# A graph network on one core: another order around the feed-forward, and a third bank for mask units

### What is the reference?

```python
# layer l of three, per graph
si = x @ attn_w[l, :d];  sj = x @ attn_w[l, d:]
scores = si[:, :, None] + sj[:, None, :] + attn_b[l]
scores = where(scores >= 0, scores, 0.2 * scores)
attn = softmax(where(mask, scores, -inf), axis=-1)
h = layernorm(x + attn @ x, g1[l], beta1[l])
x = layernorm(h + gelu(h @ W1[l] + b1[l]) @ W2[l] + b2[l], g2[l], beta2[l])
# the last layer
Wh = h @ W
e = leaky_relu((Wh @ a1)[:, :, None] + (Wh @ a2)[:, None, :])
out = elu(softmax(where(adj == 0, -1e9, e)) @ Wh)
# x + layers(relu(layernorm(x))) around either part
```

### Which lines change?

It moves the third gelu (n = 2) of a feed-forward ahead of the last pair of first normalisations, puts the first half of the eighth aggregation ahead of the first two hidden products, takes all four residuals of the first half at n = 8 in place of two at 8 and two at 9, rearranges the seventh step (k = 6) and the tables of the two steps that follow it, and lets the mask units of 15 steps go round three banks of PSUM in place of two.

```diff
-MAX_F8 = {4: (0,), 5: (1, 2), 6: (3,), 7: (4, 5), 8: (6,), 9: (7,)}
-MAX_G6 = {2: (0,), 3: (1, 2), 4: (3, 4), 5: (5, 6), 6: (7,)}
-SHIFT_G6 = {5: (0, 1), 6: (2, 3), END: (4, 5, 6, 7)}
-UNITS_G6 = {6: (0, 1), 7: (2, 3), END: (4, 5, 6, 7)}
+MAX_F8 = {5: (0, 1), 6: (2, 3), 7: (4, 5), 8: (6,), 9: (7,)}
+MAX_G6 = {2: (0,), 3: (1, 2, 3), 4: (4,), 5: (5, 6), 6: (7,)}
+SHIFT_G6 = {4: (0, 1), 5: (2, 3), END: (4, 5, 6, 7)}
+UNITS_G6 = {7: (0, 1), END: (2, 3, 4, 5, 6, 7)}
...
     if q == 8:
-        return dict(col=None, ct=0, s1=2, sj=4, r2=3, row=MAX_F8, units=UNITS_FE, shift=SHIFT_FE)
+        return dict(col=None, ct=1, s1=3, sj=5, r2=4, row=MAX_F8, units=UNITS_FE, shift=SHIFT_FE)
...
+def three_banks(q):
+    return q > 0 and q not in CARRY and not is_gat(q - 1) and q - 1 not in GAT_AT
 def score_bank(q, u):
...
+    if three_banks(q):
+        return ("R0", "R1", "TH")[u % 3]
     return ("R0", "R1")[u % 2]
# ScalarE, ffn_step
                 for n in range(NF):
-                    gelu(k, n)
+                    if n != 2 or k in GAT_FFN_LATE:
+                        gelu(k, n)
                     if n == 1:
                         ht_high(k, 2)
+                        if k not in GAT_FFN_LATE:
+                            gelu(k, 2)
                         normalise_pair(LN1, k, 3)
# ScalarE, gat_step
-                    if half and tabs["s1"] < t and tabs["s1"] == t - 1:
+                    if half and k != 6 and tabs["s1"] < t and tabs["s1"] == t - 1:
                         r2_copy(k + 1)
                     elu(g, t)
                     for u in carried(k).get(t, ()):
                         exps(k, u)
+                    if k == 6 and t == 2:
+                        r2_copy(k + 1)
# VectorE, tile_scores
                 if k == 6:
-                    tiles = {5: (4,), 6: (5,), 7: (6, 7)}.get(at, ())
+                    tiles = {END: (4, 5, 6, 7)}.get(at, ())
# VectorE, ffn_step
                     if n == 8:
-                        residual2(k, 0)
-                        residual2(k, 1)
-                    if n == 9:
-                        residual2(k, 2)
-                        residual2(k, 3)
+                        for t in range(HT):
+                            residual2(k, t)
# VectorE, gat_step
-                    early_units = k in HALF_CARRY and t != 2
+                    early_units = (k == 6 and t == 2) or (k in HALF_CARRY and t != 2)
...
+                if k == 6:
+                    finish(k)
+                    tile_scores(k, END)
+                    early_columns(k)
+                    return
                 early_columns(k)
                 finish(k)
# TensorE, unit
+                elif three_banks(q):
+                    if u >= 3:
+                        pe.wait_ge(x_done, 16 * q + u - 2)
                 elif u >= 2:
...
# TensorE, ffn_step
                     if t == NT - 1:
+                        aggregate(k, t, range(HT))
                         hidden(k, 0)
                         hidden(k, 1)
-                    aggregate(k, t)
+                        aggregate(k, t, range(HT, NT))
+                    else:
+                        aggregate(k, t)
```

### What does the profiler show before the change?

How to read it: one execution, slowest core, us unless ns; L and a number is a source line. 1 busy time by engine, 2 the same in 40 slices (tenths; PEclk the granted TensorE clock), 3 DMA queues, 4 the chain that set the end, 5 groups by cost and what they waited for, 6 DMA issues and landing times.

```text
span 2557.2 us, 41683 instructions
## 1 busy us (share of the span) xinstructions
PE 2299.9 (90%) x14721; PEld 1726.5 (68%) x14721; DVE 1839.7 (72%) x4915; ACT 1579.6 (62%) x2426; POOL 1274.2 (50%) x2199
## 2 busy tenths in 40 slices
PE   5899999997899998999989999899997999999977
PEld 4566666766666766766767767667675677677666
DVE  7676678567677776776877768768677677666775
ACT  5466566655566665665756657565666657666654
POOL 4455455653275453654446533655545456546621
PEclk9999999998999999999999999999999999999998
DMA  6212021101120112100211102111031010001000
GB/s 220 101 42 87 9 87 42 59 1 50 60 89 5 38 50 91 59 18 25 83 59 59 42 3 89 54 54 42 33 109 44 15 42 9 14 29 26 20 23 25
DMA packets 66222, 128.57 MB, mean 50 GB/s; under 512 B 12985, under 2 KB 53213, under 8 KB 62942
## 3 DMA queue, kind: packets, MB, share of 16 engines
q1 hardware_dynamic: 66014, 125.90, 14.8%
HBM read 111.20 MB, written 14.68 MB: 49 GB/s over the span
## 4 chain that ended last, share of the span: by engine, by line
PE 53%; DVE 23%; ACT 8%; issue 8%; POOL 7%; DMA 1%; DVEq 0%; SPq 0%; POOLq 0%; ACTq 0%
PE OB L1595 36%; PE FBB L1595 10%; DVE pw L1228 5%; PE RB L1595 3%; DVE mj L1204 3%; DVE junk L1146 3%; ACT nms L881 2%; DVE st L1095 2%; PE TH L1595 2%; DVE xc L1122 1%; ACT gT L858 1%; POOL rs L626 1%; POOL xc L644 1%; DVE junk L1151 1%; DVE gT L1242 1%
## 5 line engine op out<-in xcount | busy, mean ns | idle before, releaser
L1595 PE MATMUL OB<-xx,pw 128*128 128x257 f32 x4096 | 960.9, 389 | 29.5 <-DVE xc L1122 12.6
L1595 PEld LDWEIGHTS OB<-xx,pw 128*128 128x128 f32 x4096 | 771.5, 193 | 170.0 <-DVE xc L1122 18.9
L1595 PE MATMUL FBB<-hT,wb 128*128 128x512 f16 x2304 | 560.3, 381 | 52.2 <-DVE gT L1242 38.1
L1595 PE MATMUL OB<-wb,gT 128*128 128x256 f16 x4608 | 574.3, 275 | 28.9 <-DVE xc L1122 17.2
L1595 PEld LDWEIGHTS OB<-wb,gT 128*128 128x128 f16 x4608 | 449.6, 99 | 168.1 <-POOL gT L657 22.0
L657 POOL TENSOR_TENSOR gT<-g,gT 128x512 f16<-128x512 f32 x192 | 226.9, 1182 | 538.0 <-ACT gT L858 536.8
L1595 PEld LDWEIGHTS FBB<-hT,wb 128*128 128x128 f16 x2304 | 212.7, 98 | 260.2 <-DVE gT L1242 45.3
L864 ACT ACTIVATE pw<-pw,sj 128x512 f32<-128x512 f32 x512 | 336.4, 712 | 67.5 <-DVE pw L1228 66.7
L1228 DVE SCALAR_TENSOR_TENSOR pw<-r2s,sj,RB 128x512 f32<-128x512 f32 x452 | 319.9, 739 | 43.1 <-PE RB L1595 42.9
L822 ACT ACTIVATE xc<-xc,nb,rs 128x256 f32<-128x256 f32 x384 | 212.6, 590 | 196.0 <-POOL nb L629 196.0
L644 POOL TENSOR_TENSOR xc<-xc,gb 128x256 f32<-128x256 f32 x384 | 293.8, 765 | 16.1 <-ACT xc L822 16.0
(11 more groups left out here) (127 smaller groups left out, 2663.6 us busy)
## 6 DMA issues: line engine op xcount, KB each, us to landing
wb<-w_scratch SPq DMA_DIRECT2D x19, 2048.0 KB, 8.2
adjst<-in_adj SPq DMA_DIRECT2D x56, 512.0 KB, 4.1
xx<-in_x SPq DMA_DIRECT2D x16, 512.0 KB, 5.6
nm<-in_L_gnn_W SPq DMA_DIRECT2D x6, 1024.0 KB, 8.4
gb<-in_L_gnn_g SPq DMA_DIRECT2D x48, 128.0 KB, 2.9
adjst<-in_x SPq DMA_DIRECT2D x6, 1024.0 KB, 11.2
out_x<-adjst SPq DMA_DIRECT2D x48, 128.0 KB, 1.7
pw<-in_adj SPq DMA_DIRECT2D x4, 1024.0 KB, 10.3
```

The lines of the kernel that those rows point to most:

```text
L1595: return pe.matmul(o, lhsT, rhs, start=first, stop=last)
```

### How fast was the old version?

| | |
|---|---|
| time, median of 3 | 2563.79 us (2563.61 to 2567.0) |
| the profiled execution | 2558.94 us |
| its span in the profile | 2557.2 us |
| TensorE matmul busy | 2299.9 us, 90% |
| VectorE busy | 1839.7 us, 72% |
| ScalarE busy | 1579.6 us, 62% |
| GpSimd busy | 1274.2 us, 50% |

### What happened to the run time?

The kernel now needs 1.5% less time.

| | before | after |
|---|---|---|
| time, median (lowest to highest) | 2563.7 us (2563.01 to 2567.0) | 2525.06 us (2519.01 to 2526.61) |
| the profiled execution | 2558.94 us | 2526.61 us |
| its span | 2557.2 us | 2524.9 us |
| TensorE matmul busy | 2299.9 us | 2296.6 us |
| mean granted clock of TensorE | 0.985 | 0.979 |

The times of before have one run more here than in the table of before. The ratio is 0.9847, 95% interval 0.983 to 0.9865: 39 us less, between 35 and 44. The work is the same, and TensorE is busy for 3.3 us less. The 32.3 us that the span lost are therefore 29 us of TensorE standing still (257.3 before, 228.3 after), plus those 3.3 us.

What follows compares the result with a forecast made beforehand. TensorE, busy 90% of the span, was taken to set the pace, with its waits attacked; 8 + 8 + 4 + 4 + 4 = 28 us off gave 2536 us, 8 in 10 between 2512 and 2563.

Steps and rivals of the forecast that it cites:

- the bank: Mask units waiting for VectorE to read the other bank (62.5 us): a third bank in 15 of 31 prepared steps gains 8 us.
- the earlier third gelu: First products waiting for the low half of an earlier gelu: running it ahead of two normalisations gains 8 of 38.1 us.
- the residuals: Second products and next aggregation waiting for a residual (29.8 us): residuals two and three free about one mask unit earlier, 4 us.
- the split aggregation: Before the first hidden products (10.8 us wait): early first half, leaving half an aggregation less between hidden products one and three, 4 us.
- the seventh step: Four pairs of score reductions, about 5 us, leave the path to the next step's units and find room later: 4 us.
- The way to slower: Normalisations behind the third gelu make the last transpose late, about 1.2 us in some 22 feed-forwards: 2575 us; slower 0.14.

### Why the prediction came out as it did

The main cause has two parts, and in both TensorE stands still for less time. The larger is the third bank together with the new order in the feed-forwards: put back together, without the seventh step, they took 23 us off (ratio 0.9909, 0.9893 to 0.9926). The smaller is the seventh step: alone it took 12 us off (0.9955, 0.9938 to 0.9972), and the step went from 55.5 to 39.9 us. Together 35 us, of a measured 39 (35 to 44); the rest is within the intervals.

The prediction was 2536 us, 28 us less, as a sum of 8 for the bank, 8 for the earlier third gelu, 4 for the residuals, 4 for the split aggregation and 4 for the seventh step. Direction and mechanism were right in the main: TensorE was the bound, and what fell was its waiting (29 us of the 32 us in the span). Of the terms, one was too small and one had no gain of its own.

**The seventh step was the mis-sized term**: 4 us foreseen, 12 measured. The prediction read waits of 10.2 and 6.1 us around that step, but priced only the four pairs of score reductions that leave VectorE's path. (The 10.2 us are of a window of 130 us; inside the step mask units wait 5.7.) It missed two things. The new tables and the earlier copy of the row take away both of TensorE's stops inside the step, 3.1 us for exponentials and 6.1 us for shifted masks. With that half alone the kernel took 8 us less, and the step 46.8 us; the other 6.9 us of the step are the reductions' and columns' by difference, less 1.7 us that the reductions cost in the step after, where they were said to find room. And behind a stop the products were slow: 16 of an aggregation took 5.92 us in place of 3.69, with the granted clock at 0.60 in the 8 us around them. Without the stops the clock read 1.00. A low clock behind a pause, and a full one along unbroken work, agree with the Trainium skill, "TensorE: Matmul & The Clock Gate", Part 1: it says of the clock gate that "the default state is throttled, and activity releases the throttle."

**The bank, 8 us, was right by size, in part by luck**: alone it took 7 us off. The waits at mask units, the masked blocks that TensorE writes into a bank of PSUM for VectorE to read, fell by 21 us (62.5 to 41.5, all banks counted). But low halves of the gelu on GpSimd then kept TensorE 8.5 us longer, and the granted clock of these runs was lower than before (0.978 on average against 0.984), which costs some 9 us by the estimate in the last section. That part of a saved wait comes back was foreseen, though at VectorE's next work and not at GpSimd's; the clock was not.

**The residuals, 4 us, were wrong by sign when taken as a term of their own.** With the four residuals at n = 8 alone the kernel took 4 us more (ratio 1.0015, 1.0005 to 1.0024); some 2 to 3 of these are the clock's by the same estimate (0.982 on average against 0.984), so the loss itself is small, but no gain is there. The wait before the ninth second product vanished, 17.2 us. But VectorE now reads the next mask unit two residuals later, and with two banks TensorE waited 73.0 us for those reads in place of 62.5; the graph-attention products waited 7.4 us longer too.

**The gelu, residuals and split, 16 us in all, gave 6 when put in without the bank.** By difference to the residuals alone, the gelu and the split gave 10 of the 12 foreseen for them, and the residuals took 4 back.

**The bank and this order together gave 23 us, and not 7 plus 6.** The third bank lets TensorE write one mask unit further ahead, which is the time that the early residuals take from VectorE: without it the order adds 11 us to the waits at mask units (62.5 to 73.5), with it only 3 (41.5 to 44.5, all banks counted). All of TensorE's idle time shows it too: the bank alone took 6.8 us off it, the order alone 5.6, the pair 18.4, which is 6 more than their sum. The other part of the excess of 10 may be the clock's: by the estimate in the last section it cost the two parts alone some 13 us and the pair 7. The bank with the residuals and nothing else wasn't run, so how much of the excess is theirs stays open. So the sum of 24 for bank and feed-forwards hits the 23 measured by luck: the terms were added as though each stood alone, and the residuals cost time without the bank.

Of the gelu and the split aggregation, which weren't tried apart, the traces say this: the wait before the first hidden product, 10.8 us, is gone; the wait at the fifth hidden product (n = 4) fell from 30.3 to 18.6 us; and about as much came at others (n = 2, 8 and 12), so that the waits for low halves on VectorE stand at 37.9 us against 38.1. Of these, the 3.6 us at n = 8 come with the bank alone too, and some 4 at n = 12 with the residuals alone; about 2 more at n = 2, and 5.5 us for ScalarE's gelu at n = 5, come with the new order only. The way to slower that was feared, the last transpose coming late behind the moved gelu, didn't happen: that transpose waits for no normalisation before or after, and its waits for the reader of its bank are 2.6 us in both traces.

### What carries over to other kernels?

Where one engine frees a buffer earlier by reading another one later, look for who waits for the later read: moving the read brought no gain alone, since the later read cost what the freed buffer saved; with a third buffer for that reader most of the longer wait was gone (11 us more without it, 3 with it). Test such parts together, since their single gains need not add up, and look at the granted clock of each run before a difference of a few us is put down to an edit. And price a stop of TensorE by the slow products behind it as well as by its length.

### What did the runs show of the hardware?

The clock that TensorE is granted varies between runs, also in parts of the program that no edit touches. The step k = 29, graph attention, has the same instructions before and after and waits 8.3 us in both traces, but takes 47.1 us in one and 48.5 in the other, with 38.9 and 40.4 us of matmul time at granted clocks of 1.00 and 0.96. In the trace with the feed-forward's order alone, four steps of one form (k = 9, 13, 17, 21) took 86.8, 85.5, 85.6 and 86.8 us; the longer two had 1.7 us more of matmul time for the same products. The mean granted clock of the profiled run is lower after the change (0.979) than before (0.985), so the mean clock doesn't explain the gain; the clock helped in the seventh step and cost in others, as in k = 23, whose matmuls were busy for 82.7 us at 0.94 in place of 78.4 at 1.00. For the same reason a difference of 2 or 3 us between two single profiles of this kernel says little, and the ratios above come from repeated timings.

Repeated timings don't remove it all, since the kernels differ in mean clock too. Over the 33 runs of the kernel before in the experiments the mean clock went from 0.979 to 0.987 and the time with it, from 2568.0 to 2553.9 us: an estimate by a straight line through these runs is 1.5 us for each 0.001. On average they read 0.984. The bank alone read 0.978 (0.976 to 0.980, seven runs), the feed-forward's order alone 0.980, the two together 0.979, the four residuals alone 0.982, the whole change 0.981, and the seventh step alone 0.984. By that line the lower clock cost the bank alone some 9 us, the order alone 4 to 5, the two together 7 and the residuals 2 to 3. Why these kernels are granted less, no run here shows.
